# When TensorE sums the gathered edge groups within an iteration of a graph layer

## The diff under test

Within an iteration, TensorE's list of instructions is put in another order. The second group's sums stand ahead of one of two early down products of the pair, the logits and the last two up products; the third group's sums stand ahead of the first half of the shared network's first layer and of the counting product; the fourth group's sums stand ahead of the graph product, the hidden layer of the mixing and two of the shared down products. No other engine's list is touched and no product is added or left out.

```diff
                     for j in (4, 5):
                         pair_up(p, j)
-                    for j in (0, 1):
-                        pair_down(q, j)
-                    with plan.during("second"):
-                        logits(q)
-                    for j in (6, 7):
-                        pair_up(p, j)
+                    pair_down(q, 0)
                 with pe.Else():
                     with plan.during("second"):
                         transpose_xf(q)
-                        logits(q)
                 sum_group(1)
+                with plan.during("second"):
+                    logits(q)
                 with plan.during("pair"):
+                    pair_down(q, 1)
+                    for j in (6, 7):
+                        pair_up(p, j)
                     for j in range(2, KF):
                         pair_down(q, j)
                     pe.reg_add(pairs, pairs, 1)
+                sum_group(2)
                 with plan.during("second"):
                     for j in range(HALF):
                         shared_up(q, j)
                     count(q)
-                sum_group(2)
                 with plan.during("first"):
                     transpose_xn_mean(p)
                     pe.reg_add(turned, turned, 1)
                 with plan.during("second"):
                     for j in range(HALF, KF):
                         shared_up(q, j)
-                with plan.during("second"):
                     pe.wait_ge(S["o"], q)
                     pe.wait_ge(S["dyg"], pe.snap(pairs, min_val=0, max_val=PAIRS) + 1)
                     shared_down(q, 0)
                     shared_down(q, 1)
+                sum_group(3)
                 with plan.during("first"):
                     sage(p)
                     mix_hidden(p)
                 with plan.during("second"):
                     shared_down(q, 2)
                     shared_down(q, 3)
-                sum_group(3)
                 with plan.during("first"):
                     gnn(p)
```

## The computation

```python
# x: 6250 x 256; src, dst: 200000 edges, sorted by dst
xn = layernorm(x)
# 1. graph part: sum of the neighbours' rows, mean, two products
msg_sum = segment_sum(xn[src], dst); cnt = segment_sum(1, dst)
mean = msg_sum / max(cnt, 1)
gnn = relu(relu(mean @ W_l.T + b_l + xn @ W_r.T) @ W_ln.T + xn)
# 2. mixing: 8 heads, k and v normalised, kv = k^T v over all nodes, then
mix = gelu((q @ kv + xn) @ w1 + b1) @ w2 + b2 + xn
x = x + gnn + mix
# 3. mixture of experts on xf = layernorm(x): 256 -> 1024 -> 256
shared = gelu(xf @ W1s + b1s) @ W2s + b2s
top 2 of 8 experts by softmax(xf @ Wr), weights renormalised
x = x + shared + sum over the two of weight * (gelu(xf @ W1p[e] + b1p[e]) @ W2p[e] + b2p[e])
```

## The kernel as it stood

| what | value |
| --- | --- |
| time, median of 3 | 2578.65 us |
| profiled execution: its own time | 2576.62 us |
| its span | 2574.8 us |
| TensorE matmul, busy | 2146.5 us (83%) |
| GpSimd, busy | 1775.0 us (69%) |
| ScalarE, busy | 1324.9 us (51%) |
| VectorE, busy | 1112.3 us (43%) |
| TensorE clock granted, whole run | 0.919 of full speed |
| window 1200 to 1500 us: TensorE, GpSimd busy | 281.0 us, 230.2 us of 300 |

### Profiler output for the unedited kernel

How to read it: one execution, slowest core, us unless ns; L and a number is a source line. 1 busy time by engine, 2 the same in 40 slices (tenths; PEclk the granted TensorE clock), 3 DMA queues, 4 the chain that set the end, 5 groups by cost and what they waited for, 6 DMA issues and landing times.

```text
span 2574.8 us, 61645 instructions
## 1 busy us (share of the span) xinstructions
PE 2146.5 (83%) x13164; PEld 1653.0 (64%) x13165; DVE 1112.3 (43%) x4350; ACT 1324.9 (51%) x2339; POOL 1775.0 (69%) x1786
## 2 busy tenths in 40 slices
PE   0788666667999999999999999999999765588979
PEld 0444344556777777777777777777777542466768
DVE  8555434444454454544444445444444323222221
ACT  4344245555666766666656666666566312122223
POOL 1477577777777777777777777777777777465710
PEclk9898778888999999999999999999999866798989
DMA  8333344444656666566656565566566543887733
GB/s 262 99 106 106 100 117 117 118 118 149 182 163 173 188 183 186 162 177 181 186 157 182 181 187 164 174 181 186 155 184 182 178 106 108 269 253 231 219 98 133
DMA packets 273590, 424.84 MB, mean 165 GB/s; under 512 B 76409, under 2 KB 202041, under 8 KB 272794
## 3 DMA queue, kind: packets, MB, share of 16 engines
q0 software_dynamic: 94880, 231.75, 32.7%
q1 hardware_dynamic: 171914, 183.06, 22.0%
q10 hardware_dynamic: 6384, 6.42, 0.7%
HBM read 380.61 MB, written 40.48 MB: 164 GB/s over the span
## 4 chain that ended last, share of the span: by engine, by line
PE 43%; issue 20%; POOL 11%; DVE 10%; DMA 6%; DVEq 6%; ACT 3%; POOLq 1%; ACTq 0%; SPq 0%
POOL region L698 9%; PE p_y L1952 7%; PE p_agg L1715 6%; PE p_h L1908 4%; DMA region<-xn_d,idx_s 4%; PE p_h L1941 3%; PE p_agg L1752 3%; PE p_y L1914 3%; PE p_h L2039 3%; DVEq L171 2%; PE p_a L2070 2%; PE p_t L1755 2%; PE p_h L2104 1%; POOL out_rows L726 1%; POOL slot_d L717 1%
## 5 line engine op out<-in xcount | busy, mean ns | idle before, releaser
L698 POOL DMA_INDIRECT region<-xn_d,idx_s x1566 | 1498.5, 957 | 607.8 <-issue 457.8
L1715 PE MATMUL p_agg<-region,winhot 128*32 128x258 f32 x3168 | 313.6, 419 | 88.3 <-DMA region<-xn_d,idx_s 82.8
L1143 DVE TENSOR_TENSOR late<-late,p_agg 128x258 f32 x218 | 92.2, 423 | 555.9 <-issue 356.6
L1952 PE MATMUL p_y<-region 128*128 128x256 f32 x1280 | 298.3, 386 | 23.6 <-ACT region L859 23.5
L1952 PEld LDWEIGHTS p_y<-region 128*128 128x128 f32 x1280 | 237.2, 190 | 83.1 <-ACT region L859 37.3
L877 ACT ACTIVATE work<-p_h,b1s_s 128x128 f32<-128x128 f32 x384 | 109.4, 368 | 343.4 <-PE p_h L1908 342.9
L1715 PEld LDWEIGHTS p_agg<-region,winhot 128*32 128x32 f32 x3168 | 117.4, 115 | 238.9 <-issue 185.1
L1752 PE MATMUL p_agg<-part_s,placehot 96*128 96x258 f32 x528 | 184.3, 432 | 93.1 <-DVE part_s L1208 69.0
L1941 PE MATMUL p_h<-wkv_s,region 128*128 128x256 f32 x960 | 229.9, 390 | 1.2 <-issue 1.0
L1941 PEld LDWEIGHTS p_h<-wkv_s,region 128*128 128x128 f32 x960 | 178.0, 192 | 39.9 <-issue 18.5
L1914 PE MATMUL p_y<-w2s_s,work 128*128 128x256 f32 x768 | 200.9, 386 | 0.0
(11 more groups left out here) (315 smaller groups left out, 3661.6 us busy)
## 6 DMA issues: line engine op xcount, KB each, us to landing
region<-in_w1p SPq DMA_DIRECT2D x60, 1024.0 KB, 6.9
region<-in_w2p SPq DMA_DIRECT2D x60, 1024.0 KB, 7.1
region<-xn_d,idx_s POOLq DMA_INDIRECT x1566
rows_s<-slot_d SPq DMA_DIRECT2D x40, 258.0 KB
region<-in_x SPq DMA_DIRECT2D x7, 896.0 KB, 12.9
xn_d<-region ACTq DMA_DIRECT2D x7, 896.0 KB, 4.1
rows<-in_x SPq DMA_DIRECT2D x49, 128.0 KB
xnr_s<-xn_d SPq DMA_DIRECT2D x49, 128.0 KB
```

The source lines that it names most:

```text
L698: pool.indirect_dma_start(out=ring[b][:, u, 0:D], out_offset=None, in_=xn_d, in_offset=IND(ap=idx_s[:, b, u:u + 1], axis=0)).then_inc(s_ro ...
L1715: m = mm(p_win[j * WIN:(j + 1) * WIN, :], winhot[:, b % 2, PARTS[j][r], :], ring[b][:, PARTS[j][r], :], start=r == 0, stop=r == len(PARTS[ ...
L1952: m = mm(p_y[:, h, :], hid2_s[:, j, h * P:(h + 1) * P], w2p_s[0][:, j, :], start=j == 0 and h == 0, stop=j == KF - 1, skip_group_check=True)
```

## On the chip

Slower: a run takes 12.3% more time than it did.

The changed kernel takes 2896.18 us (median of 8 runs, 2887.7 to 2908.96) against 2578.76 us for the kernel before (8 runs): a ratio of 1.1229, interval 1.1208 to 1.1249, so 317 us slower. The profiled execution took 2890.53 us, with a span of 2888.7 us.

The account below looks back on a forecast made before the run. GpSimd's 36.67 us an iteration gives way to the VectorE loop: 38.0, less 0.5, plus 0.4, so 37.9 us. At 1.2 us over 40 iterations, 48 on 2578.65 gives nearly 2627; with some hidden, 2624 us, range 2582 to 2660.

Parts of the forecast that it names:

- GpSimd keeps the pace, so nothing is to be won: GpSimd issues gathers without a pause, 36.67 us an iteration; freeing a ring buffer sooner brings no real gain.
- The loop through VectorE, 34.85 + 3.13 = 38.0 us: Between second-group placings, through VectorE's late copy: 3.13 us of TensorE work moved behind the placing lengthens the 34.85 us loop.
- 1.2 us in each of 40 iterations: Iterations with a pair: 37.9 us replace GpSimd's 36.67, 48 us in all on 2578.65.
- durations at full clock behind a pause: TensorE at the second group's placing: arrives about 3 us early, waits, then does the moved work at its old 3.13 us.
- the earlier third and fourth groups: Third placing lets VectorE sum sooner, giving back about 0.5 us; fourth group may wait about 0.4 us for its copy.
- the iterations without a pair: Iterations outside the 40 with a pair: the forecast added no time for them.

## Looking back

### Why the prediction was wrong

The direction was right, the size was not: 2624 us was forecast with a range up to 2660, and 2896.18 us was measured, 317 us above the kernel before instead of 45.

**The main cause.** The second group's sums were asked for before VectorE had its copy ready. TensorE then stood idle for 3.0 to 4.4 us in each iteration with a pair, and after that pause it ran at half its clock, for 9.37 us in most of them and for a shorter while in the others. With the second group alone put back where it was, the changed kernel took 2630.32 us, so that 266 of the 317 us hang on this move. Filling the pause with useless products of zeros in the iterations with a pair brought the changed kernel down to 2750.99 us, although work was added: 145 us were the clock's. An iteration with a pair grew from 36.50 to 43.82 us; of these 7.3 us, 3.6 are the clock's (43.82 against 40.23 with the pause filled), 1.9 the second group's move with its pause filled (38.42 against 36.50), and 1.8 what the other two moves add to that (40.23 against 38.42).

**GpSimd keeps the pace, so nothing is to be won.** The trace and the runs agree: it issued transfers without a pause before, one iteration in 36.67 us, and no order of TensorE's list that was run was faster than the kernel before. No run took work off GpSimd, so that it alone sets the pace is read from the trace and not tested.

**The loop through VectorE, 34.85 + 3.13 = 38.0 us.** The size came out, with some luck. The prediction added 3.13 us of moved work to a loop of 34.85 us from one placing of the second group to the next, through VectorE's late copy. With the second group's move alone and its pause filled, so that the clock stayed up, most iterations took 38.1 us and the kernel 2658.24 us, 80 us over the kernel before. But in most of these iterations the placing followed the zeros and not the copy, in one by 0.35 us (copy ready at 1513.72, placing at 1514.07), so that the loop through VectorE alone may be up to about 0.3 us shorter than 38.1 us. The prediction counted 1.2 us in each of 40 iterations; the average grew by 1.9 us (36.50 to 38.42), and the nine iterations without a pair, which it took as unchanged, grew by 22 us together (300.78 to 322.79).

**The step that failed: durations at full clock behind a pause.** The prediction said that TensorE reaches the placing 3 us too soon, waits, and does the work afterwards, and took that work at its old durations. In the trace after, a pause of 3.41 us is followed by 9.37 us at a granted clock of 0.50, in which the work is done that takes 4.97 us at 1.00 when the pause is filled. The second group's move alone gave 2797.89 us, and the same with its pause filled 2658.24 us: 140 us for the clock, three times the 45 us of the whole forecast, which had no term for it. The Trainium skill, "TensorE: Matmul & The Clock Gate", section "What's actually happening", says that a hardware block sets the clock "based on how busy the PE has been recently"; the trace agrees, with 0.50 behind the pause and 1.00 later, once the engine had worked on.

**A second miss: the other two moves, and ScalarE.** The prediction expected that the earlier third and fourth groups might give back 0.5 us and cost 0.4. With only these two moves the kernel took 2630.32 us, 52 us more, and with the pause of the second group's placing filled they added 1.8 us to each iteration with a pair. Moving the fourth group's sums ahead makes the graph product later, and from its result to the square root for the normalisation ScalarE has a row without a gap, 9.5 us with five table loads of 1.28 us. The Trainium skill, "ScalarE: Activation LUTs", section "What ACT_TABLE_LOAD costs", gives about 1283 ns for one, and the trace has 1283 ns as the mean of its loads. VectorE's wait for that root rose from 0.27 to 2.19 us, and VectorE's late start is what TensorE's pause is made of. What this is worth depends on whether TensorE waits for that copy: with the fourth group's move alone the wait was 2.20 us too, but the kernel took only 2588.63 us, 10 us more; with all three moves and two of ScalarE's steps taken out of that row, an iteration took 38.30 us, 1.9 us less than with the pause filled instead.

**A third miss: the iterations without a pair.** The prediction gave them nothing, and the nine of them took 350.48 us instead of 300.78, 50 of the 317 us. Neither the zeros (which they did not get) nor ScalarE's other order gave this back (349.99 and 347.55 us). The traces show TensorE's waits ahead of placings for VectorE's copy grow from 22.8 to 104.3 us over the nine, part of it in exchange for waits that stood elsewhere before; the second group's move alone gave 327.39 us, the other two together 325.88 us.

**Why the parts add up to less than the whole.** The second group's move alone costs 220 us and the other two 52, together 272, but 317 were measured. Of the difference some 30 us lie in the 37 iterations with a pair, which grew by 7.32 us each, against 5.42 us with the second group's move alone and 1.09 us with the other two; another 8 lie at the end, where each of the three kernels is 7 to 10 us shorter than the kernel before, and this is not gained twice. The trace shows where the delays of an iteration meet: the late root (2.19 us) delays VectorE's copy, which TensorE waits for with 3.41 us at once; with the second group's move alone it waited 1.80 us for a GELU, worked for about 1 us and waited 2.23 us for the copy, without a late root. How the 30 us arise from this was not measured. Moving two of ScalarE's steps to where it was idle, with TensorE's list as changed, cut the root's wait to 0.42 us and the pause to 1.12 us; the clock stayed at 1.00 behind it, in 32 of 37 iterations, and the kernel took 2682.52 us, 214 us less. That is also why the clock's 145 us and ScalarE's 214 us are not to be added: the second contains most of the first.

**What GpSimd did.** With longer iterations GpSimd got its buffers at a slower rhythm: its iteration grew from 36.67 to 44.52 us, with waits of 3.94 us for TensorE and 4.57 us for VectorE that were not there before.

**What stays open.** The fourth group's move alone cost 10 us where over 26 were expected, although it makes VectorE wait 2.20 us for the root; the third adds 42 us on top of it, 26 of them in the iterations without a pair, where TensorE's waits ahead of placings for VectorE's copy rise from 27.0 to 50.5 us. How the third group's move would do alone was not tried. What decides for how long the clock falls, so that the same work took from 6.6 to 9.4 us in the changed kernel behind pauses of nearly one length, the runs do not show.

### What to carry to other kernels

Before moving an instruction ahead in an engine's list, look in the timeline for the moment at which its operand is ready; if the next placing began just when its copy ended, as in the iteration shown here (copy ready at 1523.02 us, placing at 1523.07), the work in front of it fills the wait and costs nothing there, while the same work behind it lengthens the iteration. When a reordering opens a pause on TensorE, price the work behind the pause at the lower clock as well, from rows of the trace. Look at every kind of iteration, also at those that the change seems to leave alone. Then follow each product that becomes later through the engine that consumes it: here the longest queue behind it was ScalarE's table loads, and shortening that queue paid back more than the wait it removed (5.5 us an iteration against 1.8).

### What was not expected of the hardware

- A pause of 3.41 us was followed by 9.37 us of work at a granted clock of 0.50; pauses of 0.91 and 1.12 us were followed by a clock of 1.00, and where the pause was 0.79 us the clock stood at 0.99 over 300 us. Pauses of 1.80 and 2.23 us with one down product of 1.13 us between them also brought it to 0.50, for at least the 7.16 us that were looked at. The length of one pause did not settle it: in the kernel with ScalarE's steps moved, 0.74 followed a pause of 1.05 us and 1.00 one of 2.62 us.
- Six extra products of about 2.6 us together made an iteration 3.6 us shorter (43.82 to 40.23 us).
- VectorE's step from the end of one iteration to its first addition of the next takes 5 to 6 us with nothing to wait for: 5.80 us before, 5.32 us after.
